# Two attention layers with routed experts on one core: the steps of the attention written out in a new order

**Profiler page.** How to read it: one execution, slowest core, us unless ns; L and a number is a source line. 1 busy time by engine, 2 the same in 40 slices (tenths; PEclk the granted TensorE clock), 3 DMA queues, 4 the chain that set the end, 5 groups by cost and what they waited for, 6 DMA issues and landing times.

```text
span 954.5 us, 28657 instructions
## 1 busy us (share of the span) xinstructions
PE 750.8 (79%) x10036; PEld 619.2 (65%) x10049; DVE 595.5 (62%) x1567; ACT 385.9 (40%) x907; POOL 331.7 (35%) x371
## 2 busy tenths in 40 slices
PE   7999898898577997777878777741599999999700
PEld 4767676666466885556656566541599999999700
DVE  4668877786566667477886877774444544544433
ACT  2444444344235663244443343432354445445200
POOL 0124334344440222256646566555100000000075
PEclk8999998898879998999987888765799999999955
DMA  4241222221333554143323324211411111111144
GB/s 143 68 145 55 62 76 63 69 79 45 100 103 103 173 184 153 44 128 111 113 98 99 125 85 138 74 60 62 144 47 54 45 44 49 49 44 34 34 132 132
DMA packets 50616, 85.17 MB, mean 89 GB/s; under 512 B 7920, under 2 KB 37744, under 8 KB 50288
## 3 DMA queue, kind: packets, MB, share of 16 engines
q1 hardware_dynamic: 40304, 55.34, 18.9%
q0 software_dynamic: 9664, 28.32, 9.0%
q10 hardware_dynamic: 576, 0.52, 0.2%
HBM read 55.84 MB, written 28.31 MB: 88 GB/s over the span
## 4 chain that ended last, share of the span: by engine, by line
PE 27%; POOL 12%; issue 10%; DVE 6%; DMA 4%; ACT 1%; POOLq 0%; SPq 0%; DVEq 0%; ACTq 0%
PE bank L1518 11%; PE bank L1543 11%; POOL arena L540 4%; POOL work L622 3%; POOL xg L565 2%; POOL work L548 2%; DVE work L849 1%; DMA work<-in_ctxT 1%; POOL rstd L533 1%; DVE work L868 1%; PE bank L1506 1%; PE bank L1353 1%; DVE x L906 1%; DMA work<-in_slab 1%; PE bank L1283 1%
## 5 line engine op out<-in xcount | busy, mean ns | idle before, releaser
L1518 PE MATMUL bank<-work,arena 128*128 128x128 bf16 x2496 | 198.5, 220 | 0.0
L1543 PE MATMUL bank<-arena,work 128*128 x1104 | 178.5, 273 | 3.6 <-DVE work L1195 2.4
L1518 PEld LDWEIGHTS bank<-work,arena 128*128 x2496 | 166.9, 98 | 6.1
L572 POOL DMA_DIRECT2D y<-work x44 | 31.6, 718 | 288.3 <-DVE work L1182 218.0
L533 POOL TENSOR_TENSOR rstd<-vareps,mhalf 128x1 f32<-128x1 f32 x64 | 37.6, 587 | 257.3 <-DVE vareps L832 257.3
L849 DVE TENSOR_REDUCE work<-bank 128x4 f32<-128x512 f32 x128 | 79.4, 682 | 37.5 <-PE bank L1290 21.4
L1543 PEld LDWEIGHTS bank<-arena,work 128*128 128x128 bf16 x1104 | 92.8, 98 | 9.3 <-issue 4.2
L540 POOL TENSOR_TENSOR arena<-work,arena 128x384 bf16<-128x384 f32 (+3 forms) x64 | 97.6, 1533 | 0.7
L711 ACT ACTIVATE arena<-work 128x384 bf16<-128x384 f32 (+3 forms) x64 | 50.9, 795 | 107.1 <-DMA work<-in_slab 107.1
L799 ACT ACTIVATE work<-bank,b 128x128 f32<-128x128 f32 x160 | 45.6, 368 | 110.9 <-PE bank L1518 110.9
L1216 DVE TENSOR_TENSOR work<-work 128x1024 bf16<-128x1024 f32 x40 | 49.0, 1225 | 62.3 <-ACT work L805 62.3
(11 more groups left out here) (157 smaller groups left out, 1543.0 us busy)
## 6 DMA issues: line engine op xcount, KB each, us to landing
work<-in_slab SPq DMA_DIRECT2D x32, 512.0 KB, 3.9
work<-xg SPq DMA_DIRECT2D x88, 128.0 KB, 2.1
y<-work POOLq DMA_DIRECT2D x44, 256.0 KB, 2.5
work<-in_slab SPq DMA_DIRECT2D x32, 192.0 KB, 2.4
xg<-zeros SPq DMA_DIRECT2D x36, 128.0 KB, 2.5
work<-in_ctxT SPq DMA_DIRECT2D x32, 128.0 KB, 3.3
x<-in_x SPq DMA_DIRECT2D x16, 128.0 KB, 2.6
wat<-in_wat SPq DMA_DIRECT2D x8, 256.0 KB, 5.4
```

Of the source, the lines that this page charges most:

```text
L1518: i = pe.matmul(to, column(w, c, e, most, P), v, start=(k == 0 and q == 0), stop=(k == KT - 1 and q == 2))
L1543: i = pe.matmul(bank[6 + j.par][:, 0:D], a, column(w, c, e, most, D), start=(k == 0 and q == 0), stop=(k == nk - 1 and q == 2))
```

**Timings so far.**

| | us |
|---|---|
| three runs | 954.53, 956.94, 961.73 |
| their median | 956.94 |
| the profiled execution | 956.38 |
| its span, first to last instruction | 954.5 |
| PE, DVE, ACT, POOL busy (shares of the span) | 79%, 62%, 40%, 35% |
| mean granted clock of PE | 0.886 of full speed |

**Task.**

```python
x = x + tanh(g_xattn[0]) * xattn0(layernorm(x), ctx)          # 16 heads, causal mask
x = x + tanh(g_ffn[0])   * ffn0(layernorm(x))                 # 16 experts, best 2, and a shared MLP
x = x + tanh(g_xattn[1]) * xattn1(layernorm(x), ctx, mask)    # 16 heads, mask over queries
x = x + tanh(g_ffn[1])   * ffn1(layernorm(x))                 # 8 experts, best 2
```

**Patch.** The attention stage has 16 + 3 steps, and all of them are written out on PE, DVE, ACT and POOL; there is no loop in it any more (SP's loop stays). PE's `proj_o(t-1)` goes ahead of `proj_k(t+2)` and the transposes; `rank` moves to odd steps; before `rank` and `route` PE waits for `x_ok`, DVE's `residual(t-1)` of the same step. On DVE the choices stand behind `residual`: part 0 in odd steps, part 1 in the even step after, parts 2 and 3 at the end of the odd step after that. `slot_pair` has four columns in place of two, so part 3 waits for the scatters of the pair before the last. For tile 15, `weigh_v`, `divide`, `moments`, `normalise` and the choices of the last pairs come a step earlier, and the rows of tiles 9 to 15 are scattered in steps 16 to 18 (`ROWS_LAST`). The shared MLP's pairs 0 to 3 are spread over steps 16 to 18.

```diff
-LAG = 4
-PEEL = (7, 7)
-LINKS = 14
+LAG = 3
...
+ROWS_LAST = {16: (9, 10), 17: (11, 12), 18: (13, 14, 15)}
...
 def rows_at(t):
-    if step_is(t, T + 2):
-        return [Tile(0, T - 5), Tile(0, T - 4)]
-    if step_is(t, T + 3):
-        return [Tile(0, T - 3), Tile(0, T - 2), Tile(0, T - 1)]
+    if t.v in ROWS_LAST:
+        return [Tile(0, k) for k in ROWS_LAST[t.v]]
     return [t.plus(-7)] if inside(t, -7) else []
...
-        slot_pair = sb("slot_pair", [P, 2, 2], I32)
+        slot_pair = sb("slot_pair", [P, 2, 4], I32)
```

POOL's step:

```diff
+                    rows = rows_at(t)
                     if inside(t, -1):
                         split_lo(L, t.plus(-1), 1)
...
-                    if inside(t, -2):
+                    if inside(t, -2) and t.v < T:
                         power(1, t.plus(T * L - 2))
+                    if t.v == T:
+                        power(1, t.plus(T * L - 1))
...
                     if inside(t, 0):
                         split_lo(L, t, 0)
...
+                    if t.v == T - 1:
+                        power(1, t.plus(T * L - 1))
...
-                tiles(pool, T + LAG, *PEEL, attend, gate)
+                tiles(pool, T + LAG, T + LAG, 0, attend, gate)
```

DVE's `choose`, parts 2 and 3:

```diff
                 elif part == 2:
                     need(dve, pe_rank, n.half + 1)
-                    if inside(t, 3):
-                        need(dve, pe_lg, n.v + 4)
-                    if inside(t, 5):
-                        need(dve, pe_o, n.v + 6)
...
                     for o in range(2):
-                        need(dve, scattered[o], 32 * n.half)
-                    dve.tensor_copy(slot_pair[:], m).then_inc(pair_ok, 1)
+                        need(dve, scattered[o], 32 * (n.half - 1))
+                    dve.tensor_copy(slot_pair[:, :, at4:at4 + 2], m3).then_inc(pair_ok, 1)
```

DVE's step:

```diff
-                def route_step(L, t, even):
-                    if not even and inside(t, -7):
-                        choose(L, t.plus(-7), 3)
-                    if not even and inside(t, -5):
-                        choose(L, t.plus(-5), 0)
                     if inside(t, 2):
                         normalise(0, L, t.plus(2))
-                    if inside(t, -2):
+                    if inside(t, -2) and t.v < T:
                         normalise(1, L, t.plus(-2))
-                    if not even and inside(t, -5):
-                        choose(L, t.plus(-5), 1)
                     if inside(t, -1):
                         residual(L, t.plus(-1))
-                    if inside(t, -3):
+                    if step_is(t, T - 1, T):
+                        moments(1, L, t.plus(-1), (x_ok, t.v + T * L))
+                    if L == 0 and t.v == T:
+                        shared(pair_of(0))
+                    if t.v < T:
+                        if t.v % 2 and t.v >= 5:
+                            last(t.v - 5, 0)
+                        if t.v % 2 == 0 and t.v >= 6:
+                            last(t.v - 6, 1)
+                    if step_is(t, T - 1, T):
+                        normalise(1, L, t.plus(-1))
+                    if t.v == T - 1:
+                        divide(L, t)
+                    if t.v <= T and inside(t, -3):
                         logits(L, t.plus(-3))
-                    if even and inside(t, -6):
-                        choose(L, t.plus(-6), 2)
-                tiles(dve, T + LAG, *PEEL, attend, gate)
+                    if t.v < T and t.v % 2 and t.v >= 7:
+                        last(t.v - 7, 2, 3)
+                    if t.v == T - 1:
+                        last(10, 1)
+                    elif t.v == T:
+                        last(10, 2, 3)
+                        last(12, 0, 1)
+                        if L == 0:
+                            shared(pair_of(2))
+                        logits(L, t.plus(-2))
+                    elif t.v == T + 1:
+                        last(12, 2, 3)
+                        logits(L, t.plus(-2))
+                        last(14, 0, 1)
+                        if L == 0:
+                            shared(pair_of(4))
+                    elif t.v == T + 2:
+                        last(14, 2, 3)
+                        if L == 0:
+                            shared(pair_of(6))
+                tiles(dve, T + LAG, T + LAG, 0, attend, gate)
```

PE's step:

```diff
                     if inside(t, 1):
                         proj_v(L, t.plus(1))
+                    if L == 0 and v == T:
+                        for q in pair_of(0):
+                            shared(q)
+                    if inside(t, -1):
+                        bank7_read(L, v - 1, max(0, v - 3), max(0, (v - 6) // 2))
+                        proj_o(L, t.plus(-1))
                     if inside(t, 2):
                         proj_k(L, t.plus(2))
                         need(pe, mt_ok, t.plus(T * L).v + 1)
                         turn_x(0, L, t.plus(2))
...
                         turn_x(1, L, t.plus(-2))
-                    bank7_read(L, t)
...
-                    elif t.off % 2 == 0 and inside(t, -6):
-                        rank(L, t.plus(-6))
...
+                    if v == T - 1:
+                        weigh_v(L, t)
+                    if inside(t, -1):
+                        need(pe, x_ok, v + T * L)
+                    if v % 2 and 7 <= v < T:
+                        rank(L, t.plus(-7))
+                    if v == T:
+                        rank(L, Tile(0, 10))
+                    if v <= T and inside(t, -3):
                         route(L, t.plus(-3))
-                    if inside(t, -1):
-                        proj_o(L, t.plus(-1))
...
+                    if v == T:
+                        if L == 0:
+                            for q in pair_of(2):
+                                shared(q)
+                        bank7_read(L, T, 14, 6)
+                        route(L, t.plus(-2))
+                    elif v == T + 1:
+                        bank7_read(L, T, 15, 6)
+                        rank(L, Tile(0, 12))
+                        if L == 0:
+                            shared(Tile(0, 4))
+                        bank7_read(L, T, 15, 7)
+                        route(L, t.plus(-2))
+                        if L == 0:
+                            shared(Tile(0, 5))
+                    elif v == T + 2:
+                        if L == 0:
+                            shared(Tile(0, 6))
+                        bank7_read(L, T, 16, 7)
+                        rank(L, Tile(0, 14))
...
```

More of the change, by code:

```diff
@@ L195, in tiles @@
         gate.trips = trips
-    with eng.Fori(0, trips) as r:
-        for i in range(unroll):
-            step(Tile(r, first + i, unroll))
+    if trips:
+        with eng.Fori(0, trips) as r:
+            for i in range(unroll):
+                step(Tile(r, first + i, unroll))
     if gate:
@@ L948, in choose @@
+                    link(dve.tensor_tensor(tmp, logits_, over_e(m[:, part, :]), ALU.is_equal))
+                    link(dve.tensor_tensor(tmp, tmp, revs, ALU.mult))
+                    link(dve.tensor_reduce(r, tmp, AX.X, ALU.max))
+                    link(dve.tensor_tensor(oh[:, part], over_e(r), revs, ALU.is_equal))
                     if part == 0:
-                        step(6, dve.scalar_tensor_tensor(out=rest, in0=oh[:, 0], scalar=-3e38, in1=pair, op0=ALU.mult, op1=ALU.add))
+                        link(dve.scalar_tensor_tensor(out=rest, in0=oh[:, 0], scalar=-3e38, in1=pair, op0=ALU.mult, op1=ALU.add))
@@ L1038, in attend, with last @@
                 def attend(t, L=L, loaded=loaded):
-                    even = t.off % 2 == 0
+                    def last(k, *parts):
+                        for part in parts:
+                            choose(L, Tile(0, k), part)
                     if inside(t, 0):
                         scores(L, t)
-                    if inside(t, -1):
+                    if inside(t, -1) and t.v < T:
                         divide(L, t.plus(-1))
@@ L1488, in _ @@
+                tiles(pe, T + LAG, T + LAG, 0, attend)
                 if L == 0:
```

135 lines of the change are left out of this document (53 added, 82 removed).

**Predicted.** The prediction took no engine as the bound of the attention, but waits between engines in four places. Gains of 13.4 + 14.4 + 14 + 7.6 = 49.4 off 956.38 gave 907.0 us, range 890 to 936.

**After the run.** Change in run time: -4.3%.

The changed kernel takes 917.04 us (median of four runs, 911.43 to 917.52), the kernel before 955.74 beside it: a ratio of 0.957, with an interval of 0.951 to 0.963. The prediction was 907.0 with a range of 890 to 936. The sign, the range and three of the four terms held; the term of layer 1's steps did not.

What follows compares the result with a forecast made beforehand.

Steps and rivals of the forecast that it cites:

- the four terms: Gains in the steps and last steps of both layers: 13.4, 14.4, 14 and 7.6, in sum 49.4.
- the term of layer 1's steps: Layer 1's four pairs: from 129.90 to 115.5, three at 29.5 and the last at 27, a gain of 14.4.
- Layer 0's steps: Layer 0's four pairs: from 113.65 to three at 25.5 and one at 23.8, a gain of 13.4.
- the lower bound of 24.2: Layer 0's pair of steps if neither engine waits: PE's own work, 2 x 12.08.
- the 25.5 taken: Layer 0's looped pairs: 24.2 plus 1.3 for one stall in the tight odd step.
- Layer 0's last steps: After layer 0's tile 15: two scatter waits removed, 8.0, and choices a step sooner, 5.9; gain 14, bounds 8.0 and 16.9.
- the two waits of the earlier trace rows: Layer 0's last steps: DVE waits 3.63 and 4.39 for scatters before overwriting `slot_pair`; four columns remove both, 8.0.
- hidden by the split: Layer 1's odd steps: part 3 done by about 13.5, before POOL reaches `scatter` at 15.9, so its wait costs nothing.
- the chain it set as a bound: Layer 1: row maxima to the next tile's exponentials, 27.8, plus some 1.2 of scores; no pair shorter than 29.0.
- The first rival: POOL's splits catch the moved choices in odd steps: 4 x 2.3 in layer 1, 4 x 1.4 in layer 0; 922, chance 0.18.
- Layer 1's last steps: After layer 1's tile 15: earlier choices, seven rows at 3.23 each, ending at 664.5 against 672.1, a gain of 7.6.
- Nothing in the experts: Layer 1's experts: the prediction said nothing changes there, a gain of 0.

Runs made afterwards that it cites:

- the last run: Changed kernel with layer 1's whole POOL splits moved beside DVE's work from PSUM, and a row's scatter one step later: 881.8 us, ratio 0.925.

**Why the prediction was right, and where it was not.**

**Layer 0's steps, 13.4 predicted, 12.5 measured.** The mechanism is as told, though the numbers agree so well in part by luck: no wait of over 0.8 ahead of the transposes, and 0.7 in all of `residual` for the projection, in ten steps. The working counted four pairs; these went from 113.65 to 103.90, so 9.8, and the pair before them, which it left out, gave 2.7. Two pairs, of 24.1 and 24.7, come down to about the lower bound of 24.2; two of 27.6 and 27.8 stand over the 25.5 taken. In these two DVE waited 2.9 and 2.5 for loads of `x`, for which the sum has no term; whether that made them longer isn't shown. The prediction put no price on the loop for itself; written out alone, the old order already gives 4.8. That `x_ok` costs nothing while `residual` runs early was right (0.3 in ten steps); with the choices back ahead of it, the wait is 10.0.

**Layer 0's last steps, 14 predicted, 14.3 measured,** with the parts otherwise divided, so that two errors cancel, each about as large as the spread of that stretch: the two waits of the earlier trace rows were worth 10.4, not their own 8.0, and the rest 4.1, not 5.9. The granted clock of the stretch went from 0.81 to 0.90 with the four columns, which may be the 2.4.

**Layer 1's steps, 14.4 predicted, 2.4 measured: the step that failed.** The step is the wait of `scatter` for `slot_pair`, taken as hidden, and what the split behind it then meets. The prediction said that part 3 is done by about 13.5 after the row maxima, that POOL reaches `scatter` at 15.9, and that the wait is "hidden by the split". Counted as in the sum, `slot_pair` was written 14.7 to 17.0 after the row maxima in the four odd steps, and POOL stood ready for the scatter at 12.5 to 17.7; in three of them it had to wait. In the rows above the split itself catches part 3, `slot_pair` is 2.6 late, the scatter waits 1.31, and the second split is pushed onto L865. Two steps later a choice of part 0 is caught and the wait is 2.70; in the last pair no choice is caught, but POOL, which has no rows left to gather, is there sooner, and the wait is 4.71. The prediction priced such a wait at one microsecond of chain for each; in truth it decided what of DVE's work the next split falls on.

Some 8 of the 14.2 that the conversions lost come behind these three waits; the other 6 fell on them without one, so the wait isn't the whole cause. And the chain it set as a bound, 29.0 a pair, isn't one for the work itself: with POOL's order changed, pairs of 22.8 to 29.5 were run with all the splits done. Whether it would bind in the old order of POOL, without the catches, isn't shown.

The first rival had the mechanism, a DVE instruction caught beside a split, and a price of 9.2 for layer 1 (four times 2.3), but the wrong instruction: the choices lost 11.7, less than the 15.5 that they lost in the kernel before. What rose is the loss of the two conversions, L865 and L867, from 3.4 to 14.2, and the prediction never looked at them. The trace of the kernel before had the sign: the same conversion (there L853) was caught in five of its ten steps already, by splits that ended behind the row maxima:

```profile
525.32 2.14 POOL L540 TENSOR_TENSOR arena<-work,arena 128x1024 f32 x1
526.77 0.72 DVE L853 TENSOR_SCALAR work<-work 128x16 bf16<-128x16 f32 x1
```

In layer 0 it is the same with a shorter split (384 columns, 0.92): four scatters waited 2.7 to 3.2 for `slot_pair`, as the prediction expected, and behind each of them a conversion was caught and took 1.4 to 1.6. But PE waited only 3.0 for it in ten steps, and the choices lost 6.4 in place of 13.7, so the rival's 5.6 there was not lost.

**Layer 1's last steps, 7.6 predicted, 10.6 measured.** The seven rows follow each other at 3.24 (610.95 to 630.40, six intervals), as forecast from 3.23. What was mis-sized is the way to the first of them: `low_rows` of tile 9 starts 19.6 after tile 15's row maxima, against 22.4 in the sum, since `slot_pair` was written 13.8 after them and not 17.4.

**Nothing in the experts** was right for layer 1. The 3.4 around layer 0's experts is spread over loads and the way to layer 1 and was not looked into.

The rule of the Trainium skill that the prediction weighed ("SBUF — State Buffer", section "Who interferes with whom") says more than was used. A DVE instruction with at most one input in SBUF outside certain modes doesn't contend, a reduction never does, and a `tensor_scalar` can be in such a mode. The traces agree as far as they go: the 128 row maxima took 0.673 to 0.693 and the 32 reciprocals 1.744 to 1.758 in the changed kernel and in the last run, where 45 and 16 of them ran beside a split, and L865, a `tensor_scalar` of 16 columns, took 2.85. That such a mode held L865 no trace shows. Read to the end, the section names both the kind of instruction that was hit and the places where a split is harmless.

**What to carry to other kernels.**

Where a trace shows two engines locking each other out, an instruction that is moved must be placed against the other engine's long instructions, not only against its own queue: list which of DVE's instructions can be caught, and let POOL's long ones start by a semaphore beside those that can't. A wait that seems hidden also sets when everything behind it starts; ask what that will then stand beside. Look for the instructions that are caught already, before the change: their list is in the trace. And price "written out" by itself, with the old order, before crediting the new one.

**What had not been expected.**

An instruction of DVE can be caught before the split is on record: L865 began at 480.13 and L965 at 474.40, 0.67 and 0.61 ahead of the splits that they ended with, while POOL is still recorded in the issue of an indirect transfer. Whether that transfer's issue or the split held them isn't shown; others of the same lines that ran beside such an issue alone took 0.17 to 0.33. And two splits in a row let nothing through between them: 4.88 for an instruction of 0.17 beside 4.23 of splits, 4.92 in the changed kernel and 4.79 in the kernel before, where the prediction put two splits in a row at 4.3 at most.
